# A curvature flow and a residual convolution on one core: the ring of neighbours spread over 128 partitions, the split and the blend moved within a period, the buffer between the two stages laid out by patch

**Trace summary.** One profiled execution on the slowest core, in us unless ns is written; L12 is line 12 of the kernel. 1 busy time (PEld: TensorE's weight loads), 2 busy tenths in 40 slices (PEclk: granted clock), 3 DMA queues, 4 the chain that ended last, 5 costly groups with the idle time before them and its releaser, 6 DMA issues. The chain is left out here.

```text
span 40597.9 us, 445411 instructions
## 1 busy us (share of the span) xinstructions
PE 34779.5 (86%) x120896; PEld 22578.0 (56%) x120896; DVE 34223.0 (84%) x31730; ACT 33168.8 (82%) x33722; POOL 20444.4 (50%) x7685
## 2 busy tenths in 40 slices
PE   5888888888888888888888888888888888888999
PEld 3555555555555555555555555555555555554444
DVE  8999999999999999999999999999999999994111
ACT  5888889888888889888888889888888889885333
POOL 3555555555555555555555555555555555551000
PEclk9999999999999999999999999999999999999999
DMA  7555556555555555555555556555555556554333
GB/s 181 79 78 79 79 75 76 77 79 79 79 79 79 79 74 76 77 79 79 78 78 79 79 74 77 77 79 78 79 79 79 78 76 76 77 78 88 99 99 97
DMA packets 2728323, 3335.51 MB, mean 82 GB/s; under 512 B 2236356, under 2 KB 2236484, under 8 KB 2422212
## 3 DMA queue, kind: packets, MB, share of 16 engines
q1 hardware_dynamic: 2727364, 3324.78, 56.8%
HBM read 626.33 MB, written 301.47 MB: 23 GB/s over the span
## 5 line engine op out<-in xcount | busy, mean ns | idle before, releaser
L645 PE MATMUL tame_slot<-tame_split,tame_M 128*128 128x512 f32 x51200 | 15359.2, 422 | 5684.4 <-DVE tame_ux L516 3252.1
L645 PEld LDWEIGHTS tame_slot<-tame_split,tame_M 128*128 128x128 f32 x51200 | 9234.4, 192 | 11664.9 <-DVE tame_cross L516 3060.2
L645 PE MATMUL tame_slot<-tame_halo,tame_M 112*128 112x512 f32 x51200 | 14449.7, 404 | 0.0
L357 POOL TENSOR_TENSOR tame_split<-tame_U,tame_split 128x1024 fp32r<-128x1024 f32 x2560 | 6230.8, 2434 | 12957.1 <-ACT tame_split L392 12957.1
L645 PEld LDWEIGHTS tame_slot<-tame_halo,tame_M 112*128 112x128 f32 x51200 | 9855.4, 192 | 2544.4
L369 POOL TENSOR_TENSOR tame_ux<-tame_ux,tame_cross 128x1024 f32<-128x1024 f32 x2560 | 8063.4, 3150 | 436.3 <-POOL tame_ux L363 436.3
L363 POOL TENSOR_TENSOR tame_ux<-tame_ux,tame_uy 128x1024 f32<-128x1024 f32 x2560 | 6151.2, 2403 | 2695.9 <-DVE tame_uy L516 2695.9
L655 PE MATMUL tame_slot<-tame_uxy,tame_unit 128*128 128x512 f32 x10240 | 4962.0, 607 | 7.2 <-DVE tame_slot L539 7.2
L432 ACT ACTIVATE tame_slope<-tame_slope 128x2048 f32<-128x2048 f32 x2560 | 4894.9, 1912 | 0.0
L427 ACT ACTIVATE tame_slope<-tame_slope 128x1024 f32<-128x1024 f32 x2560 | 2717.5, 1062 | 2153.1 <-issue 2151.1
L558 DVE TENSOR_TENSOR tame_uyy<-tame_slot,tame_slope 128x1024 f32<-128x1024 f32 x2560 | 3135.7, 1225 | 1201.1 <-PE tame_slot L655 1189.8
(11 more groups left out here) (58 smaller groups left out, 36779.3 us busy)
## 6 DMA issues: line engine op xcount, KB each, us to landing
tame_halo<-tame_split SPq DMA_DIRECT2D x2560, 520.0 KB
tame_halo<-tame_split SPq DMA_DIRECT2D x2560, 260.0 KB
tame_halo<-tame_split SPq DMA_DIRECT2D x5120, 65.0 KB
xin<-mixed SPq DMA_DIRECT2D x672, 319.0 KB, 4.3
tame_U<-in_x SPq DMA_DIRECT2D x256, 512.0 KB, 3.7
tame_stage<-in_x SPq DMA_DIRECT2D x128, 1024.0 KB, 8.4
mixed<-tame_stage SPq DMA_DIRECT2D x1024, 128.0 KB, 2.5
out<-res SPq DMA_DIRECT2D x672, 192.0 KB
```

The source lines that it names most:

```text
L357: nc.gpsimd.tensor_tensor(split_rows(c, 1), half_rows(c), split_rows(c, 0).bitcast(F32), ALU.subtract).then_inc(lo_ready, 2)
L645: last = nc.tensor.matmul(ps[name][:, b * BANK:(b + 1) * BANK], M[0:lanes, matrix, :], rows(c, part)[:, b * y:(b + 1) * y, :], start=(n < ...
```

**Old kernel.**

| what | before |
|---|---|
| median of the timed runs | 40639.29 us (40620.17 to 40643.75) |
| the profiled execution | 40599.69 us, span 40597.9 us |
| busy over the span: PE / DVE / ACT / POOL | 86% / 84% / 82% / 50% |
| flow, 15000 to 18000 us | 208 periods (one L432 of ScalarE each) |
| flow, 20000 to 23000 us: PE / DVE / ACT busy | 2601.54 / 2788.15 / 2665.23 us, PEclk 0.98, DMA share 0.59 |
| convolutions, 38500 to 39500 us: PE / DVE / ACT busy | 983.81 / 141.86 / 345.21 us, PEclk 0.99, DMA share 0.36, 99 GB/s |
| DMA packets | 2728323, of them 2236356 under 512 B; the main queue took 56.8% of 16 engines' span |

**Computes.**

```python
# x: (8, 16, 512, 512) float32
def derivs(u):                      # depthwise 3x3 Sobel, zero padding, each clipped to +-10
    ux, uy = dwconv(u, SOBEL_X), dwconv(u, SOBEL_Y)
    return ux, uy, dwconv(ux, SOBEL_X), dwconv(ux, SOBEL_Y), dwconv(uy, SOBEL_Y)

def step(u):                        # 10 times
    ux, uy, uxx, uxy, uyy = derivs(u)
    g2 = ux * ux + uy * uy
    K = clip((uxx * uyy - uxy * uxy) / ((1 + g2) ** 2 + EPS), -5, 5)
    H = ((1 + uy*uy) * uxx - 2*ux*uy*uxy + (1 + ux*ux) * uyy) / (2 * sqrt(1 + g2 + EPS) ** 3 + EPS)
    u = u + DT * clip(alpha * K + beta * clip(H, -5, 5), -1, 1)
    return pad(u[:, :, 1:-1, 1:-1], mode="edge")

mix = 0.7 * u_after_10_steps + 0.3 * x
out = conv3x3(relu(conv3x3(mix, w1) + b1), w2) + b2 + mix     # 16 -> 16 channels, zero padding
```

**Patch.**

- The ring: the neighbours that the halo tile holds go to partitions 0, 4, 8, ... (left), 1, 5, 9, ... (right) and so on, over all 128 partitions, and the matrices' rows go with them. The tile is zeroed once, and the products over it take 128 partitions instead of 112. The place of even and odd pixel columns is swapped.
- The split: copying a half to its high part (ScalarE) and its low part (GpSimd) is done for half k-4 in period k, not k-3.
- At the end of ten steps: the scaling of x on ScalarE is done for half k-3 after the copy of ux, not for k-2 at the end of the period; the blend on VectorE comes after multiply_first, not first in the period; SyncE waits for the blend after its copies, not ahead of them; the loads of x for the blend move too.
- The buffer mixed is laid out by pixel row mod 16 and patch column, so an image is stored with one DMA of whole partitions' rows. A unit of the convolutions is loaded in pieces of 64 elements, one or two DMAs, with no columns beyond the edge; VectorE copies these (wrap), two small copies a unit. The two side products of a 3x3 row are each made in two halves of 256 columns, so a convolution takes one matmul of 512 columns and four of 256 instead of three of 512. The units of a batch are written out instead of looped.

```diff
 def place(c):
 
-    return c // 2 + c % 2 * (PC // 2)
+    return c // 2 + (1 - c % 2) * (PC // 2)
 
 
 def ring_runs():
 
 
-    left, right, top, bottom = place(PC - 2), place(0), (PR - 2) * PC, 0
+
+    left, right, top, bottom = place(PC - 1), place(1), (PR - 2) * PC, 0
     return [
-        (left, PC // 2, 2 * PR, -1), (right, PC // 2, 2 * PR, 1),
-        (top, 1, 2 * PC, -WIDE), (bottom, 1, 2 * PC, WIDE),
-        (top + left, PC // 2, 4, -WIDE - 1), (top + right, PC // 2, 4, -WIDE + 1),
-        (bottom + left, PC // 2, 4, WIDE - 1), (bottom + right, PC // 2, 4, WIDE + 1),
+        (left, PC // 2, 2 * PR, -1, 0, 4), (right, PC // 2, 2 * PR, 1, 1, 4),
+        (top, 1, 2 * PC, -WIDE, 2, 8), (bottom, 1, 2 * PC, WIDE, 6, 8),
+        (top + left, PC // 2, 4, -WIDE - 1, 3, 32), (top + right, PC // 2, 4, -WIDE + 1, 7, 32),
+        (bottom + left, PC // 2, 4, WIDE - 1, 11, 32), (bottom + right, PC // 2, 4, WIDE + 1, 15, 32),
     ]
 
...
-    for first, step, n, shift in RING:
+    ring = [None] * P
+    for first, step, n, shift, to, apart in RING:
         down = (shift + WIDE + 1) // WIDE - 1
         across = shift - down * WIDE
-        ring += [(pixel[k][0] + down * PR, pixel[k][1] + across * PC) for k in range(first, first + n * step, step)]
+        for m in range(n):
+            r, c = pixel[first + m * step]
+            ring[to + m * apart] = (r + down * PR, c + across * PC)
     for f, name in enumerate(ORDER):
         down, across, divisor = FIELDS[name]
         reach = len(down) // 2
         for m, pixels in ((f, inside), (len(ORDER) + f, ring)):
-            for k, (sr, sc) in enumerate(pixels):
+            for k, source in enumerate(pixels):
+                if source is None:
+                    continue
+                sr, sc = source
...
-        halo = [sb(f"halo{j}", [HALO, 2, RUN], F32R) for j in range(2)]
+        halo = [sb(f"halo{j}", [P, 2, RUN], F32R) for j in range(2)]
...
             def exchange(i, j, part):
-                at = 0
-                for m, (first, step, n, shift) in enumerate(RING):
-                    if m // (len(RING) // 2) == part:
-                        sp.dma_start(halo[j][at:at + n, :, :].bitcast(F32),
-                                     split[i][first:first + (n - 1) * step + 1:step, :,
-                                              BEFORE + shift:BEFORE + shift + RUN].bitcast(F32)).then_inc(halo_in[i], 16)
-                    at += n
+                for first, step, n, shift, to, apart in RING[part * 4:part * 4 + 4]:
+                    sp.dma_start(halo[j][to:to + (n - 1) * apart + 1:apart, :, :].bitcast(F32),
+                                 split[i][first:first + (n - 1) * step + 1:step, :,
+                                          BEFORE + shift:BEFORE + shift + RUN].bitcast(F32)).then_inc(halo_in[i], 16)
...
             def store(r, i):
-                rows = mixed[bass.ds(r // (C // SLOTS), 1), :, bass.ds(r % (C // SLOTS) * SLOTS + i, 1), :].rearrange(
-                    "b (y r) o w -> (b o r) y w", r=PR)
-                tile = stage[i % 2][:, :].rearrange("p (y x) -> p y x", x=PX)
-                for to, col, x0, n in ([(PX + k * PX, k, 0, PX) for k in range(PC)]
-                                       + [(1, PC - 1, 0, PX - 1), (PX + PC * PX, 0, 1, PX - 1)]):
-                    sp.dma_start(rows[:, :, to:to + n],
-                                 tile[place(col):P:PC, :, x0:x0 + n]).then_inc(stored[i % 2], 16)
+                image = mixed[bass.ds(r // (C // SLOTS), 1), :, bass.ds(r % (C // SLOTS) * SLOTS + i, 1), :, :]
+                sp.dma_start(image.rearrange("b r o g c -> (b r o) g c"), stage[i % 2][:, :]).then_inc(stored[i % 2], 16)
 
             def period(t, k, kind, r):
-                closing = kind in ("closing", "last")
-                c = k - 3
-                if exists(kind, c) and ends(kind, c):
-                    sp.wait_ge(blended, r * CHUNKS + (c % CHUNKS + 1))
-                    sp.sem_inc(stage_done, 1)
-                    if goes_on(kind, c):
-                        load_half(r + 1, c % CHUNKS)
-                for i, there in ((0, closing and k == 0), (1, closing and k == 1), (2, closing and k == 6),
-                                 (3, kind in ("opening", "tail") and k == 0)):
-                    if there:
-                        load_stage(r, i)
                 filling = k % 2 == 0 and kind != "tail" and not (kind == "last" and k == CHUNKS - 2)
                 image, j = (k + 2) % CHUNKS // 2, (k + 2) % 4 // 2
                 if filling:
@@ -334,6 +319,19 @@
                     exchange(image, j, 1)
                 if exists(kind, c):
                     edge_rows(t, c)
+                closing = kind in ("closing", "last")
+                if k == 6 and closing:
+                    load_stage(r, 2)
+                if k == 0 and kind in ("opening", "tail"):
+                    load_stage(r, 3)
+                if k in (6, 7) and kind in ("first", "opening"):
+                    load_stage(0 if kind == "first" else r + 1, k - 6)
+                c = k - 3
+                if exists(kind, c) and ends(kind, c):
+                    sp.wait_ge(blended, r * CHUNKS + (c % CHUNKS + 1))
+                    sp.sem_inc(stage_done, 1)
+                    if goes_on(kind, c):
+                        load_half(r + 1, c % CHUNKS)
                 c = k - 4
                 if exists(kind, c) and ends(kind, c) and c % 2:
                     store(r, c % CHUNKS // 2)
...
                 if exists(kind, k - 1):
                     second_terms(t, k - 1)
                     numerator_h(t, k - 1)
-                if exists(kind, k - 3) and goes_on(kind, k - 3):
-                    low(t, k - 3)
+                if exists(kind, k - 4) and goes_on(kind, k - 4):
+                    low(t, k - 4)
...
                     log_power(t, k - 1)
                 if exists(kind, k):
                     copy_ux(t, k, fresh)
+                if exists(kind, k - 3) and ends(kind, k - 3):
+                    scale(r, k - 3)
                 if exists(kind, k - 1):
                     inverse_k(t, k - 1)
                 if exists(kind, k):
@@ -482,13 +483,11 @@
                 if exists(kind, k):
                     square_slope(t, k, fresh)
                     copy_uyy(t, k, fresh)
-                if exists(kind, k - 3) and goes_on(kind, k - 3):
-                    next_high(t, k - 3, kind, r)
+                if exists(kind, k - 4) and goes_on(kind, k - 4):
+                    next_high(t, k - 4, kind, r)
                 if exists(kind, k):
                     square_uxy(t, k, first)
                     logs(t, k)
-                if exists(kind, k - 2) and ends(kind, k - 2):
-                    scale(r, k - 2)
...
+            nc.vector.memset(halo[0][:, :, :].bitcast(F32), 0.0)
+            nc.vector.memset(halo[1][:, :, :].bitcast(F32), 0.0).then_inc(ring_zeroed, 1)
...
             def period(t, k, kind, r):
-                if exists(kind, k - 3) and ends(kind, k - 3):
-                    blend(t, k - 3, r)
                 if exists(kind, k - 1):
                     term_uxx(t, k - 1)
                     term_uxy(t, k - 1)
@@ -613,6 +612,8 @@
                     clip("ux", t, k)
                     clip("uy", t, k)
                     multiply_first(t, k)
+                if exists(kind, k - 3) and ends(kind, k - 3):
+                    blend(t, k - 3, r)
                 if exists(kind, k - 1):
                     curvature_k(t, k - 1)
...
-                for matrix, lanes, rows in ((f, P, split_rows), (len(ORDER) + f, HALO, halo_rows)):
+                for matrix, lanes, rows in ((f, P, split_rows), (len(ORDER) + f, P, halo_rows)):
...
-    PW = MIXED
+    PW = W + 2 * PX
+    HALF = W // 2
     BUFS = 6
-    ROUNDS = (UNITS - 2) // BUFS
     assert IN * C == P and OLD_P == 32 and UNITS % 2 == 0 and BUFS % 2 == 0
-    assert ROUNDS * BUFS == UNITS - 2 and 0 < LAST_HIDDEN < NEW
+    assert (UNITS - 2) % BUFS == 0 and 0 < LAST_HIDDEN < NEW
+
+    def rows_of(u):
+
+        first, last = max(u * NEW - 1, 0), min(u * NEW - 1 + IN, H)
+        cuts = [first] + [y for y in range(first + 1, last) if y % PR == 0] + [last]
+        return [((a - (u * NEW - 1)) * C, a, b - a) for a, b in zip(cuts, cuts[1:])]
+
+    def loads_before(u):
+
+        return sum(len(rows_of(w)) for w in range((u - 1) % BUFS + 1, u + 1, BUFS))
+
+    EACH_BATCH = [loads_before(UNITS - 1 - BUFS + j) for j in range(BUFS)]
...
-            def load(b, u, k):
-                rows = mixed[bass.ds(b, 1), bass.ds(u * NEW - 1, IN), :, 1:PW - 1]
-                sp.dma_start(xin[k][:, 1:PW - 1], rows.rearrange("b r c w -> (b r c) w")).then_inc(x_in[k], 16)
-
-            def store(b, u, v, j, which=None):
-                sp.wait_ge(out_ready, v + 2)
-
-                skip = 1 if which == "top" else 0
-                rows = (LAST if which == "bottom" else NEW) - skip
```

(195 more changed lines are left out.)

7 lines of the change are left out of this document (1 added, 6 removed).

**Estimate beforehand.** VectorE was taken to bound the flow and TensorE the convolutions. 40,640 - 1,200 (blend waits) + 220 (halved matmuls) + 150 (small DMA pieces) gave about 39,800 us, range 39,350 to 40,400.

**Outcome.** Change in run time: -4.7%.

| | before | after |
|---|---|---|
| median of the timed runs | 40630.49 us (40620.17 to 40643.75) | 38699.26 us (38697.66 to 38704.32) |
| ratio to before | | 0.9525, 95% interval 0.9508 to 0.9541 |
| flow 15000 to 18000 us: periods (L432, after L431) | 208 | 222 |
| flow: DMA share | 0.59 | 0.33 |
| convolutions: units per 1000 us | 190 | 189 |

The kernel is 1,931 us faster, 4.75%; the forecast was 840 us faster with at most about 1,290.

A forecast was written before the change was run, and what follows sets the result against it.

The forecast's parts named there:

- VectorE sets the period and the blend is its one large hole: Flow: VectorE busy some 13.3 of each 14.4 us period; its one large hole is the blend ending ten steps.
- The size of the hole: Flow, end of ten steps: 128 x (9.1 + 2.0), about 1,420 us; 1,050 to 1,400 off the path, most likely 1,200.
- some 3 us of the wait would be left: Flow: with the blend some 6 us later, about 3 of 11.0 us to the edge row's landing remain, DMAs no faster.
- the scaling ready in time: Flow, blending periods: ScalarE's scaling would be ready for the later blend, ending its 2.0 us waits.
- can only shorten the exchange, which PE hardly ever waits for: Flow: the ring spread over all partitions only shortens an exchange TensorE hardly waits for; no gain counted.
- the late split was slack without effect: Flow: the later high/low split has a period of slack; no time counted for it.
- The convolutions, forecast 370 us slower: Convolutions, TensorE the limit: 220 us added for halved matmuls and 150 us for small DMA pieces.
- matmuls of 256 columns: Convolutions: 219 ns passes close to 190 ns weight loads; 20 ns added on 16 passes, 220 us over 688 units.
- small DMA pieces at 80 ns each: Convolution loads: 1024 pieces of 256 B, 5.1 us a unit, close to TensorE's 5.6; 150 us added.
- The forecast's way to a slower kernel: Convolutions: pieces at 120 ns, 8.4 us DMA a unit, 2,150 us more, kernel about 41,600; slower given 0.11.

**Why the prediction was wrong.**

The prediction was 39,800 us, range 39,350 to 40,400, and the kernel took 38,699: right in direction, about 840 us forecast and 1,931 measured.

**The main cause.** At the end of each ten steps eight halves are blended, and in the kernel before those periods took 18.6 to 27.6 us instead of the ordinary 13.3; after the change they take 15.0. With the one late period of 16.6 us a round that is gone too, that is (75.5 - 15.4) us in each of 32 rounds, 1,923 us, practically the whole gain; ordinary periods are 13.32 us in both kernels. Two parts of the change made it, and neither is enough by itself. The spread ring alone (the halo tile's rows strided over all 128 partitions), put on the kernel before, gave 977 us (39,620). All the rest with the ring's rows packed side by side as before gave 1,097 us (39,500). The changed kernel with only the blend and its scaling moved back to the head of the period took 39,597 us, 898 more than the changed one. The ring brings the edge copies and the load of x for the blend in time; the later place takes the blend out of the way of the instructions that feed TensorE.

**That VectorE sets the period and the blend is its one large hole: held.** VectorE's wait list of 3000 us before has 108.7 us for the edge copies and 24.4 for the scaling; after, the blend waits for nothing.

**The size of the hole, forecast as the sum of the blend's own waits, 128 x (9.1 + 2.0) = 1,420 us, of which 1,200 were to be had: the step that failed, mis-sized by 700 us.** The flow gave 1.9 ms. A wait at the head of the slowest engine's order was not paid once here. The periods in which the blend waited 2.0 us for the scaling were 5.4 us longer than ordinary ones: 2.0 us of wait, 1.2 us of the blend's own work, 1.4 us in which VectorE then waited for TensorE at the sum of the cross term, and some 0.6 us more at its next wait for TensorE. The wait list of 3000 us before has it (total us, times, longest):

```profile
DVE tame_uyy L558 <- PE tame_slot L655: 97.0, 201, 1.8
...
DVE tame_cross L535 <- PE tame_slot L645: 34.6, 24, 1.5
```

With the blend put back first in the changed kernel the same shows: TensorE stood 3.1 us a time for the product term behind the blend (55.3 us, 18 times), and VectorE 1.4 us for TensorE (22.6 us, 16 times).

The trace says why TensorE was late: its clock was down. While it stood idle behind the blend, its granted clock fell from 1.00 to 0.50 (from 2.4 to 1.2 GHz), and its next groups of four matmuls took 2.07 and 1.91 us instead of 1.21 and 1.11. Over the whole kernel before, in the 257 periods in which the clock was at the lower level ahead of that sum, VectorE waited 1.43 us for it in the mean; in the other 2,303 it waited 0.02 us. This is read from the trace; no run held the clock and the wait apart.

The measure to take was the length of a blending period less that of an ordinary one and less the blend's own 1.2 us: 75.5 us a round less 8 x 1.2, about 2,100 us in all, where the listed waits make 44.4 x 32 = 1,420. As an estimate from the wait lists, the 700 us are made up so: all 1,420 us of the listed waits went and not 1,200; VectorE's waits for TensorE fell from 34.6 to 14.8 and from 97.0 to 80.1 us in 3000 us with three rounds each, some 390 us in 32 rounds; and some 105 us are the late period of 16.6 us.

**That some 3 us of the wait would be left: wrong with the ring as it was made.** With the ring packed, the edge copies were still 4.8 us late for the later blend in two of its eight periods a round. In two others, of 22.5 us, the load of x for the blend was late instead, and the scaling that needs it kept the blend waiting 6.4 us; the forecast had the scaling ready in time. With the ring spread no wait was left. The forecast said that a spread ring "can only shorten the exchange, which PE hardly ever waits for", and gave it nothing. TensorE did wait for it once a round in the kernel before, in a period of 16.6 us (3.3 us too long, about 105 us in all), and with the spread ring alone that period took 13.3 us. Above all, the edge copies stand behind the exchange in the same queue, and the load of x in the changed kernel too: packets of 8320 bytes, 1014 ns before, take 516 ns after, and the edge row could be issued 10.1 us after the exchange instead of 17.4. Who waits for a transfer is also who waits for what is queued behind it.

Why the spreading helps is told by where the rows land. Sides of 32 partitions took 1066 and 1146 ns a packet in partitions 0 to 31 and 32 to 63, the same at 0 to 31 and 64 to 95, much the same (1058 and 1190 ns) at every second partition of 0 to 63, and 315 and 322 ns at every fourth of 0 to 127. The Trainium skill, SBUF — State Buffer, section "Door 1: The DMA port swizzle (why `[64,N]` ≈ `[32,N]`)", says that partitions 0 to 63 reach no more of the 16 ports than 0 to 31, about 27 GB/s a port; these traces agree (0 to 31 packed and every second of 0 to 63 took about the same), and 8320 bytes in 315 ns are 26.4 GB/s. Its section "Can I just issue two DMAs to hit both halves?" says that only a single transfer over the whole array reaches all ports. That agrees too: with the left side as one block in the lower half and the right side as one in the upper, packets took 1070 and 1147 ns and the kernel 39,518 us.

**That the late split was slack without effect: wrong by 250 us.** Undone alone it cost that: 38,949 us. ScalarE's copy of the next image's half then waits for a load issued after the blend, 2.3 us a time. With the blend put back first in the changed kernel, split and layout together brought nothing that shows (a round was 44.3 us longer than ordinary periods make it, against 45.2 with the spread ring alone on the kernel before). So it pays beside a late blend; that it pays there alone is inferred from these two runs.

**The convolutions, forecast 370 us slower: wrong, they took about 7 us more** (from the flow's last log to the end 3705.0 us before and 3712.0 after; in the mean of all 688 units 5.28 us instead of 5.26). Of the 370, 220 us were for matmuls of 256 columns: from the start of one pass to the next a 512-column pass took 429 ns in the median and one of 256 columns 216, half of it, with the 190 ns of each weight load hidden beneath. And 150 us were for small DMA pieces at 80 ns each: the 192,000 pieces of 256 B in a millisecond took 18.1 ns in the mean, 22% of 16 engines. The 80 ns came from pricing the exchange's packets at the rate of the convolutions (99 GB/s at a share of 0.36, so 17 bytes a ns or some 480 ns), when they took 1014; what was left over went to the small packets, which in the flow before took 16 to 17 ns. The forecast's way to a slower kernel, small pieces at 120 ns each, falls with it.

**What to carry to other kernels.**

Price a hole at an engine's head as the longer period less the ordinary one and less the work that stays, not as the wait in the list. The other engines stand idle behind it and come back late, and TensorE came back at half its clock. When a small transfer is waited for, look at what is queued ahead of it and where in SBUF that lands: 32 rows spread over all 128 partitions took less than a third of the time per packet of 32 rows side by side. And put work whose result is wanted late, like a blend, behind the instructions that feed the other engines.

**What the runs showed of the hardware that was not expected.**

- The packets to 32 partitions in one half of the array took 3.4 to 3.7 times as long as those over all of it, left against left and right against right (1058 to 1190 ns against 315 to 322), where half of the ports would by itself make a factor of two, an estimate from the port count of the Trainium skill, SBUF — State Buffer, section "Door 1: The DMA port swizzle (why `[64,N]` ≈ `[32,N]`)". What makes up the rest is open.
- In the kernel before TensorE's granted clock was at its lower level for 208 of 3000 us though TensorE is busy for 86% of the span. Each of the first eight falls in that stretch, all in one round's blending periods, came while TensorE stood idle for 3.3 to 12.3 us. The ordinary periods ahead of the blends had 1.00.
- In the changed kernel the slowest packets are the 32 that follow the sides, 1288 ns in the median: by the order of issue those of the top, which are read from 16 partitions lying side by side. That the source is the reason was only argued, and the 32 behind them speak against it: by the order of issue they are those of the bottom, also read from 16 adjacent partitions, and took 614 ns.
- A piece of 256 B from DRAM took 18 ns in the median, 14 bytes a ns; one of 2552 B in the convolutions before took 102 ns, 25 bytes a ns. The small one is dearer by byte and far from dear: the loads of a unit need 64 x 18.1 = 1.2 us of each engine in 5.3.
